# Other segment sizes, and POOL's gathers paced by the steps from each segment's end

### What does this kernel compute?

```python
x = L0_attn_x
x = x + _layernorm(_L0_attn_ref(_layernorm(x), ...))      # 4 S4D layers
...
# _L0_ffn_ref on _layernorm(x), E = 8 experts, two per token
probs = jax.nn.softmax(x @ router_w.T, axis=-1)
topk_weights, selected_experts = jax.lax.top_k(probs, 2)
for e in range(E):
    ew = jnp.sum(topk_weights * (selected_experts == e), axis=-1, keepdims=True)
    h = x @ w1[e].T
    gate = jax.nn.silu(h[:, :I])
    y = h[:, I:] * gate @ w2[e].T
    out = out + y * ew
...
x = x + _layernorm(ffn_out)
```

### What was edited?

Segments of 12, 20, 16 and 12 token tiles take the place of 12, 16, 16 and 16, and the choices follow them (12, 24, 16, 12 for 12, 20, 16, 16). The pieces of the end become ten with the dense one, where there were eight. The scatters wait for a later transpose and for the step `LEAD` = 1 behind their count where it was 4. The gathers of the second and third segment wait for steps counted from the end of their segment, two gathers to a step; those of the first and last keep the count of all transfers.

```diff
--- before.py
+++ after.py
@@ -41,7 +41,7 @@
 
 
 
-CHOICES = ((0, 12), (12, 20), (32, 16), (48, 16))
+CHOICES = ((0, 12), (12, 24), (36, 16), (52, 12))
 LAST_QUADS = [(first + n) // 4 - 1 for first, n in CHOICES]
 CHOICE_OF = [c for c, (_, n) in enumerate(CHOICES) for _ in range(n // 4)]
 MOST_CHOICE = max(n for _, n in CHOICES)
@@ -49,7 +49,7 @@
 DENSE = (3,)
 DENSE_CHOICES = [CHOICE_OF[q] for q in DENSE]
 
-SEGMENTS = ((0, 12), (16, 16), (32, 16), (48, 16))
+SEGMENTS = ((0, 12), (16, 20), (36, 16), (52, 12))
 SEGS = len(SEGMENTS)
 MOST = max(n for _, n in SEGMENTS)
 XP = 2 * P
@@ -72,7 +72,7 @@
 
 Z2_BY_DVE = 2
 
-GATHERED = [(0, 12), (16, 16), (32, 16), (48, 8), (56, 4), (60, 2), (62, 2)]
+GATHERED = [(0, 12), (16, 16), (32, 4), (36, 12), (48, 4), (52, 4), (56, 4), (60, 2), (62, 2)]
 PIECES = [(4 * q, 4) for q in DENSE] + GATHERED
 assert sum(n for _, n in PIECES) == TILES
 
@@ -125,6 +125,8 @@
 STEPS = DENSE_STEPS + EXPERT_TILES
 assert DENSE_STEPS % UNROLL == 0 and (EXPERT_TILES - LOOPED) % UNROLL == 0
 DENSE_LOOPED = 2
+
+LEAD = 1
 
 
 class Step:
@@ -647,16 +649,22 @@
 
             transfers = [0]
 
-            def in_step():
+            def in_step(stored=None):
 
 
                 d = transfers[0]
                 transfers[0] += 1
                 if d < 36:
                     if d % 3 == 0:
-                        pool.wait_ge(s_z2T, 4 + d // 3)
-                elif d % 2 == 0 and d >= 46:
-                    pool.wait_ge(s_hid, (d - 36) // 2 - 4)
+                        pool.wait_ge(s_z2T, min(6 + d // 3, QUADS))
+                    return
+                if stored is None:
+                    step, second = (d - 36) // 2 - LEAD, d % 2
+                else:
+                    step, second = stored
+                if 0 < step < STEPS:
+                    if second == 0:
+                        pool.wait_ge(s_hid, step)
 
             def scatter(g, from_dma=0, to_dma=None):
 
@@ -681,7 +689,8 @@
                         pool.wait_ge(s_yt[m], 16 * len(range(m, FIRSTS[g] + XTS[g], RING)))
                 for k in range(2):
                     for t in range(first, first + n):
-                        in_step()
+                        i_g = 2 * (first - SEGMENTS[g][0]) + k * n + t - first
+                        in_step((DENSE_STEPS + FIRSTS[g] + XTS[g] + 2 + i_g // 2, i_g % 2) if 0 < g < SEGS - 1 else None)
                         nc.gpsimd.indirect_dma_start(
                             out=y_of(k, t)[:, 0, :], out_offset=None, in_=y_sorted[g][:, :],
                             in_offset=bass.IndirectOffsetOnAxis(ap=slot[:, k, t:t + 1], axis=0)).then_inc(s_gath[i], 16)
```

### Where does the old version spend its time?

The page is one execution under the profiler, slowest core; times in us unless marked ns, Lnnn a source line. Parts: engine busy times, 40 slices in busy tenths (PEclk is TensorE's granted clock), DMA queues, the critical chain, the costliest instruction groups (busy, mean ns, idle before and its releaser), DMA issues.

```text
span 1126.4 us, 25371 instructions
## 1 busy us (share of the span) xinstructions
PE 727.7 (65%) x8523; PEld 610.8 (54%) x8524; DVE 761.7 (68%) x1889; ACT 561.1 (50%) x1197; POOL 509.2 (45%) x704
## 2 busy tenths in 40 slices
PE   0049087895779486967788747668778818926800
PEld 0038086664767386747766536546656707815700
DVE  8987957696669767795759965466556606704797
ACT  7539920394118710592038754335556607704854
POOL 2114234264426543374427667665664271171075
PEclk9999589896989798998889855799999958956955
DMA  7808799927995399909950012113344323322224
GB/s 288 316 5 248 244 385 367 352 98 264 386 347 219 135 374 332 373 10 359 387 235 1 10 65 84 40 48 107 126 120 127 112 56 107 111 69 76 89 78 147
DMA packets 120744, 205.48 MB, mean 182 GB/s; under 512 B 18380, under 2 KB 43480, under 8 KB 119768
## 3 DMA queue, kind: packets, MB, share of 16 engines
q1 hardware_dynamic: 112984, 188.66, 47.4%
q0 software_dynamic: 7680, 15.74, 4.7%
HBM read 167.40 MB, written 36.96 MB: 181 GB/s over the span
## 4 chain that ended last, share of the span: by engine, by line
issue 31%; PE 24%; POOL 20%; DVE 11%; ACT 7%; another core or an unknown queue 5%; DMA 2%; POOLq 1%; SPq 0%; ACTq 0%; DVEq 0%
PE bank L1186 9%; POOL zbuf L612 6%; PE bank L1205 5%; POOL rstd_of L601 4%; POOL toep L685 3%; PE bank L1021 3%; PE bank L999 2%; DVE glu_work L1786 2%; POOL sums L592 1%; DMA toep<-kernels_dram 1%; PE bank L1145 1%; ACT glu_work L958 1%; ACT toep L895 1%; ACT ln_tmp L884 1%
## 5 line engine op out<-in xcount | busy, mean ns | idle before, releaser
L1186 PE MATMUL bank<-toep 128*128 128x256 f16 x1248 | 166.7, 283 | 73.2 <-issue 39.1
L1021 PE MATMUL bank<-zbuf,toep 128*128 128x128 f16 (+3 forms) x3328 | 146.1, 206 | 94.9 <-DVE zbuf L1401 72.3
L1021 PEld LDWEIGHTS bank<-zbuf,toep 128*128 128x128 f16 x3328 | 142.4, 102 | 99.3 <-issue 51.1
L1186 PEld LDWEIGHTS bank<-toep 128*128 (+1 forms) x1248 | 120.3, 101 | 106.1 <-issue 88.9
L612 POOL TENSOR_TENSOR zbuf<-zbuf,w_cur 128x256 f32<-128x256 f32 x120 | 91.2, 761 | 141.0 <-DVE zbuf L1465 141.0
L670 POOL DMA_INDIRECT z_sorted<-toep x120 | 120.0, 1000 | 67.1 <-remote 29.8
L1465 DVE TENSOR_REDUCE zbuf<-bank 128x256 f32<-128x512 f32 x128 | 87.0, 687 | 72.6 <-PE bank L1021 72.6
L1056 PE MATMUL bank<-wo_cur,glu_work 128*128 128x256 f32 x512 | 134.3, 407 | 2.6 <-ACT glu_work L829 2.2
L1786 DVE TENSOR_TENSOR glu_work<-bank,glu_work 128x512 f32<-128x512 f32 x104 | 71.7, 689 | 81.2 <-issue 41.8
L829 ACT ACTIVATE glu_work<-bank,unscale_cur 128x512 f32<-128x512 f32 x64 | 42.8, 668 | 162.9 <-PE bank L1043 162.8
L685 POOL DMA_INDIRECT toep<-y_sorted,toep x64 | 69.9, 1092 | 110.8 <-DMA y_sorted<-toep 91.9
(11 more groups left out here) (269 smaller groups left out, 1500.9 us busy)
## 6 DMA issues: line engine op xcount, KB each, us to landing
toep<-kernels_dram SPq DMA_DIRECT2D x104, 1024.0 KB, 14.0
glu_work<-kernels_dram SPq DMA_DIRECT2D x16, 1024.0 KB, 14.2
toep<-z_sorted SPq DMA_DIRECT2D x88, 128.0 KB
y_sorted<-toep SPq DMA_DIRECT2D x88, 128.0 KB
z_sorted<-ln_tmp SPq DMA_DIRECT2D x3, 3072.0 KB, 23.5
toep_last<-kernels_dram SPq DMA_DIRECT2D x8, 1024.0 KB, 14.1
hres<-in_x SPq DMA_DIRECT2D x1, 4096.0 KB, 13.1
toep<-in_x SPq DMA_DIRECT2D x1, 4096.0 KB, 23.9
```

The source lines that it names most:

```text
L1021: last = MM(dst[:, d * (B // 4):, :], toep_slot(g)[:, c, d * P:(d + 1) * P, k], z_conv[:, 0:QUADS - d * (B // 4), g * GROUP + c].rearrange ...
L1186: last = MM(out[:, piece % 2 * XP:(piece % 2 + 1) * XP], w1_row[:, pw, bass.ds(e + piece * P, P)], xT_s[:, px * XP:(px + 1) * XP], start=( ...
```

### What were the times without the change?

| | before |
|---|---|
| median of 3 runs (lowest, highest) | 1132.31 us (1129.48, 1133.68) |
| the profiled execution's time, its span | 1128.13 us, 1126.4 us |
| PE busy | 727.7 us (65%) |
| DVE busy | 761.7 us (68%) |
| ACT busy | 561.1 us (50%) |
| POOL busy | 509.2 us (45%) |
| POOL's gathers (L685) | 120, from 829.2 to 1117.3 us |

### Faster or slower?

Change in run time: -3.4%.

The changed kernel takes 1093.6 us (median of 4 runs, 1090.44 to 1097.3); the kernel before takes 1132.99 us (4 runs, 1129.48 to 1133.73). The ratio is 0.9659, 95% interval 0.9621 to 0.9698: 39 us faster. The profiled execution of after is the slowest of its four (1097.3 us, span 1095.6), that of before the fastest of its four (1128.13 us, span 1126.4), so the two traces differ by only 31 us.

What follows compares the result with a forecast made beforehand. The prediction took TensorE to bound the expert steps at full pace, slowed by back-to-back gathers, and DVE the end. It summed 1132 - 36 (steps) + 2 (end) + 3 (first step) to about 1101 us, predicting 1100, range 1086 to 1121 us.

Steps and rivals of the forecast that it cites:

- What bounds the steps: In the 104 expert steps: a step at full pace is bounded by TensorE, at 11.6 matmuls per us.
- the cost of a gather: In the expert steps: TensorE loses 1.0 to 1.3 us per back-to-back gather, 0.5 us where two go with a step.
- The sum for the expert steps: Second and third segments: 64 burst gathers costing about 72 us become 72 paced ones costing about 36; gain 36 us.
- The end: Last segment: DVE takes over as bound; minus 3 us of waits, plus 4 to 5 for two more pieces; 2 us more.
- The later first step: Before the expert steps: the later third choice delays the first step by an estimated 3 us.
- The strongest way to the other side: Expert steps: each gather costs 1.1 us wherever it stands, 8 more inside, giving 1146 us; slower by over 0.5%: 0.06.

### Why the prediction held, but for one term and one size

**What bounds the steps, and the cost of a gather.** The prediction read from the trace before that TensorE loses 1.0 to 1.3 us for each gather that POOL issues back to back, and 0.5 us where two go with a step. Both held in kernels that hadn't been built then. With the gathers' new waits taken out TensorE ran 26 products in 45 us beside 32 gathers, where it runs 11.6 per us without gathers: 1.3 us lost to each. With the new waits it lost 0.48 and 0.56 us to each in the changed kernel, and 0.5 with the old segment sizes.

**The main cause.** The gain comes from the waits that spread the gathers of the second and third segment: with the new waits but the old sizes the kernel took 1080.82 us where before took 1128.61 beside it (ratio 0.9568), and the changed kernel with these waits alone taken out took 1138.13 us. The new segment sizes work against it: alone they made the kernel slower (1145.29 us, ratio 1.0134), since eight more gathers fall among the steps (11.6 us more) and the part behind the last step is longer (3.8 us more).

**The sum for the expert steps** was a gain of 36 us (64 gathers at about 1.1 us before, 72 at 0.5 after). The traces show 32.8: from 370.7 to 337.9 us. The prediction took all 72 as evenly spread; the first six of each segment still ran back to back.

**The end**, behind the last step, was put at 2 us more: VectorE takes over from POOL's gathers as the bound, with two more pieces. That held, and the size was off by 2: it grew from 59.3 to 63.1 us. The prediction took 3 us of waits off VectorE; it lost 1.5 us of waiting for gathers, but gained 3.3 us of waiting between its small operations and ScalarE's roots in shorter pieces. With the old sizes, 32 gathers and the old pieces it was 58.1 us, so the smaller last segment with its two more pieces brought nothing here. The two weren't run apart. An estimate from these numbers: without the 2.5 us of busy time and the 3.3 us of waiting that came with ten pieces, 63.1 would be about 57 us, so a smaller last segment had some 1 us to give at most.

**The later first step**, 3 us for the later third choice, is the term that missed. The first product of the steps started 1.8 us earlier after the change. Seven kernels with the same code up to there have it anywhere from 686.7 to 694.6 us, so an effect of 3 us can be neither seen nor excluded. With the same waits of the scatters, the new sizes had it 2.9 and 1.3 us later than the old ones, one trace each. What the prediction put at nothing is the scatters' later waits: the two kernels without them started their steps latest, at 696.4 and 699.3 us.

**The strongest way to the other side** was that a gather costs TensorE 1.1 us wherever it stands. That fell: the paced gathers cost half. What it had right is that the average alone isn't enough. With eight gathers in a row for four steps, so as many per step as in the changed kernel, each cost 0.9 to 1.1 us, and the kernel took 1120.09 us.

**What the prediction left out** is why a wait for the step helps. It isn't the tie to TensorE: with no such wait, but a pause of three tiny POOL operations after every second gather, the kernel took 1080.56 us; with two operations 1135.52 us. A pair of gathers then took 3.2 us on average with three and 2.86 with two. The change works since a step with two gathers, at 3.2 us, leaves that room.

The timed difference, 39.4 us, is larger than the 30.8 us between the profiled spans, as the profiled run was the fastest of four before and the slowest of four after; the predicted 1100 us lies 6 us above the measured 1093.6. The terms of the prediction add up to 31 us, the spans differ by 30.8: so close a match is luck, as the steps came out 3.2 us and the end 1.8 us worse than forecast, and the first step 4.8 us better.

### What carries over to other kernels?

Where an engine of the critical path shows single instructions with "issue" ahead of them while POOL issues indirect transfers in an unbroken row, the transfers themselves are the suspect, and the trace has the price: products per us in that stretch against a stretch without them. Put room between the transfers (here 3.2 us for two on average was enough and 2.86 wasn't), by a wait on a step or by POOL's own small operations, and don't let a backlog run off at once. Before a last piece is made smaller so that its transfers end sooner, look at whether another engine already fills that time.

### What did the runs show of the hardware that was not expected?

- While POOL issued indirect transfers every 1.25 us, TensorE nearly stopped (26 products in 45 us instead of some 520), at either size of row: 512 bytes (1138.13 us) or 64 bytes (1137.13 us). The granted clock was 0.50 in that stretch, its lower level of 1.2 GHz, and 1.00 in stretches without gathers. The low clock follows the stall and doesn't cause it: in a run of eight gathers the rate had fallen to 65 products in 10 us with 0.98 granted, and 0.63 was granted only in the pause behind them; and the lower level could only halve a rate that fell twentyfold.
- The dependence on the spacing is close to a step: pairs every 2.5, 2.65 and 2.86 us gave steps of 386.6, 390.1 and 377.8 us in all, pairs every 3.2 us on average gave 327.9. One run at each pause; where between 2.86 and 3.2 the step lies isn't shown.
- The stall comes late and outlasts the gathers. In a run of eight, TensorE still ran twelve products without a hole beside the first three gathers and started single ones from the fourth on. Behind the last gather the engines picked up 1.8 us later after 8 in a row, 4.1 after 28 (the kernel before) and 6.3 after 40 (the changed kernel without the gathers' waits). That looks like a backlog which grows by 0.15 to 0.2 us with each gather issued at 1.25 us, so an estimate of 1.4 to 1.5 us per gather for what works it off; it fits the step between pairs of 2.86 and of 3.2 us, and it is a reading of three traces, not shown by a run of its own. Eight in a row already cost 0.9 to 1.1 us each.
- Which part of the chip is taken up, so that other engines' instructions start late, stays open. The waits are labelled "issue" and "remote", in which the profile sees no releaser; the runs exclude the bytes moved and the tie to the step, but not the number of rows or packets, and don't show what it is. The Trainium skill, "Runtime: NRT & Kernel Launch", section "Instruction fetch mechanics", says that each engine's sequencer fetches its instructions by a DMA queue of its own and that a taken branch out of the fetched window waits for it. The traces don't point there: they record the packets of two instruction queues, 80 in the whole run of the kernel before, and none of them falls between 890 and 1020 us of it, where both bursts lie, nor between 890 and 1046 us of the changed kernel without the gathers' waits.
